# Graph-attention and ternary-FFN kernel: edge keys in half-size blocks in two buffers, mask tables set and read back in pieces, one tile's moments on ScalarE

## The chip, the cores and the metric

The kernel runs on one core of one Trainium2 chip. The metric is the device time of one execution in microseconds (us). Runs of a kernel are compared by their median; the profile shows one execution of its own.

## What is computed

The input is 384 nodes of 1024 features, and a list of 12672 edges with a type each. Cut to what matters here:

```python
x = x + gnn(_layernorm(x), edges, types)      # graph attention, 16 heads of 64
x = x + ffn(_layernorm(x))                    # 1024 -> 4096 -> 1024, ternary weights

# gnn: two projections in a row for each of q, k, v, then masked attention
q2 = ((h @ wq.T + bq) @ wiq.T + biq)          # k2 and v2 in the same way
mask = jnp.full((384, 384), -jnp.inf).at[src, dst].set(softplus(w)[type - 1])
attn = softmax(q2 @ k2.T / 8 + mask[None])    # for each head
out = (attn @ v2) @ wo.T + bo

# ffn: Wq = clip(round(W / (mean|W| + eps)), -1, 1) for W1 and W2
out = relu(x @ Wq1.T + b1) @ Wq2.T + b2
```

Where two edges name the same cell of the mask, the later one counts. All values are float32.

## The kernel before

Everything is written out by hand for the five engines, with semaphores; there is no scheduler, and each engine and each DMA queue takes its instructions in program order. Float32 matrices are split into a high and a low part (`_hi`, `_lo`), and each product is three matmuls (`passes`).

**Stages of TensorE.** Normalized rows are transposed (L1007). Stage 1 (`project1`) makes q, k and v: 24 slabs of weights, `s = 3 * i + j`, each with 24 matmuls. ScalarE makes a slab's high part (`split`, L473), VectorE its low part (`split`, L713), in three slots of `raw`, `w_hi` and `w_lo`; SyncE reloads a slot (`fetch_slab`, L270) when its low part is made. The value stage has 8 slabs of 18 matmuls. Then `stage2(i)`, i from 0 to 8: it projects head pair i and attends for pair i - 1. After that come the output projection, the second layer norm and the FFN.

**Mask.** A mask cell is written by position: GpSimd runs 99 indirect DMAs (L395, `CH = 99`), each with 128 edges, in turn over five tables in DRAM (`TABLES = 5`), so that a table gets its next DMA only when the one before it has landed (`scattered[t]`). Before that SyncE sets the tables: table 0 to the diagonal, the others to zero (L245, L247). After that GpSimd reads the five tables back whole (L400), and VectorE lays them over each other for the three tiles of 128 nodes (`make_mask`, L793), before the scores of the first pair (`mask_scores`, L809).

**Cells.** Within one chunk of 128 edges a cell may occur twice. VectorE finds such losers by comparing an edge's key with the keys of the chunk (`compare`, L726, one instruction a chunk), and writes the cell numbers of a block of chunks (L738, `cells_made`), for which the scatters wait. The keys come as a broadcast from DRAM, 16 chunks a block (`CPI = 16`, 1 MB), into one buffer, `key_bc`. SyncE fetches block b when block b - 1 is used up:

```python
                sp.wait_ge(keys_used, b)
                sp.dma_start(key_bc[:, 0:n * P],
```

The wait stands in SyncE's queue behind the slabs of step i, and ahead of those of step i + 1. Blocks 1 to 6 are compared in steps 1 to 6 of stage 1.

**Magnitudes.** The thresholds of the ternary weights need the mean of |W| over 64 slabs. ScalarE adds them up one by one (`magnitudes`, L488) in gaps of the stages: 18 in stage 1, 14 in the value stage, four in each `stage2` from 0 to 7. SyncE loads them into four slots of `stream` (`fetch_gamma`, L263).

**Start.** VectorE takes the moments of the three tiles of x (L701), the scales, the normalized halves (L693) and the low parts of the transposed rows (L743); GpSimd makes the low parts of slabs 0 and 1 (`low_early`, L376), ScalarE waits for the bias `b1c` (`const_in`) before it splits slab 2. GpSimd's maximum over partitions (L403) stands between the read-back and its splits of `stage2` weights (`split_slot`, L411 and L413).

Of the kernel before, what the change touches and what calls it, by code (L numbers as in the profile page):

```python
# [31 lines left out]
P = 128  # L32
# [10 lines left out]
CPI = 16  # L43
TABLES = 5
CPT = -(-CH // TABLES)
CELL_BLOCKS = (0, 4, *range(16, CH, CPI))
# [33 lines left out]
def gnn_ffn_kernel(nc, x, edge_rows, edge_cols, edge_w, w_slabs, biases, bo, ffn_slabs, b1, b2, out):  # L80
# [3 lines left out]
    with ctx:  # L84
# [21 lines left out]
        mv = sb("mv", [P, NT, 2], F32)  # L106
        ln_s = sb("ln_s", [P, 6, NT], F32)
# [32 lines left out]
        table_sb = [zeros, *(sb(f"table_sb{t}", [P, NT, N], F32, edges) for t in range(2, TABLES))]  # L140
# [23 lines left out]
        bank = [ctx.enter_context(nc.psum_tensor(f"bank{i}", [P, 512], F32)) for i in range(8)]  # L164
        v2_of = [v2[:, :, :, 2 * h:2 * h + 2].rearrange("p n a b c -> p n a (b c)") for h in range(2)]
# [3 lines left out]
        key_bc = probs[:, 0:6, :].rearrange("p a b -> p (a b)")  # L169
# [6 lines left out]
        key_out, key_in = sem("key_out"), sem("key_in")  # L176
# [12 lines left out]
        h_made = sem("h_made")  # L189
        gamma_done = sem("gamma_done")  # L190
# [3 lines left out]
        tables_set = sem("tables_set")  # L194
        scattered = [sem(f"scattered{t}") for t in range(TABLES)]
        table_in = [sem(f"table_in{t}") for t in range(TABLES)]
# [31 lines left out]
        def _(sp):  # L228
            sp.dma_start(ew[:], edge_w.partition_broadcast(P)).then_inc(ew_in, 16)
            for n in range(NT):  # L230
                sp.dma_start(xs[:, n], x[n * P:(n + 1) * P]).then_inc(x_in[n], 16)
            sp.dma_start(rows_i[:], edge_rows).then_inc(rows_in, 16)
            sp.dma_start(cols_i[:], edge_cols).then_inc(edges_in, 16)
            sp.dma_start(bias[:], biases).then_inc(const_in, 16)

            sp.wait_ge(key_made, 1)
            sp.dma_start(key_dram.rearrange("(c p) -> c p", p=P), key_rows[:]).then_inc(key_out, 16)
            sp.dma_start(raw[:, 0], w_slabs[0]).then_inc(raw_in[0], 16)
            sp.wait_ge(key_out, 16)
            sp.dma_start(key_bc[:, 0:CPI * P],  # L240
                         key_dram[0:CPI * P].partition_broadcast(P)).then_inc(key_in, 16)
            for j in range(1, 3):
                sp.dma_start(raw[:, j], w_slabs[j]).then_inc(raw_in[j], 16)
            sp.wait_ge(first_made, NT + 1)
            sp.dma_start(tables[0].rearrange("(n p m) o -> p n (m o)", n=NT, p=P), first_table[:]).then_inc(tables_set, 16)  # L245
            for t in range(1, TABLES):
                sp.dma_start(tables[t].rearrange("(n p m) o -> p n (m o)", n=NT, p=P), zeros[:]).then_inc(tables_set, 16)  # L247
            sp.dma_start(b1c[:], b1).then_inc(const_in, 16)

            def fetch_keys(b):  # L250

                n = min(CPI, CH - b * CPI)
                sp.wait_ge(keys_used, b)
                sp.dma_start(key_bc[:, 0:n * P],
                             key_dram[b * CPI * P:(b * CPI + n) * P].partition_broadcast(P)).then_inc(key_in, 16)

# [15 lines left out]
            for i in range(KO):  # L272
                for j in range(3):
                    fetch_slab(3 * i + 3 + j)
                    if j < G_STAGE1[i]:
# [24 lines left out]
            for i in range(1, PAIRS + 1):  # L300
                for j in range(2):
                    fetch_pair(i, j)
                    for _ in range(G_PAIRS // 2):
                        fetch_gamma(next(gammas))
# [36 lines left out]
        def _(pool):  # L341
# [32 lines left out]
            def low_early(j):  # L374
                pool.wait_ge(w_hi_made, j + 1)
                g.tensor_tensor(w_lo[:, j], raw[:, j], w_hi[:, j].bitcast(F32), ALU.subtract).then_inc(w_lo_made, 1)  # L376

            low_early(0)
# [7 lines left out]
            low_early(1)  # L386

            pool.wait_ge(tables_set, 16 * TABLES)
            for c in range(CH):
# [8 lines left out]
            for t, dest in enumerate((mask_n, *table_sb)):  # L398
                pool.wait_ge(scattered[t], 16 * len(range(t, CH, TABLES)))
                g.dma_start(dest[:], tables[t].rearrange("(n p m) o -> p n (m o)", n=NT, p=P)).then_inc(table_in[t], 16)  # L400

            pool.wait_ge(b1_max, 1)
            g.partition_all_reduce(hs[:, 1:2], hs[:, 0:1], P, bass.bass_isa.ReduceOp.max).then_inc(b1_all, 1)  # L403

# [39 lines left out]
        def _(eng):  # L444
# [13 lines left out]

            step(a.activation(ew_s[:, 4], ew_s[:, 0], ACT.Sqrt))
# [7 lines left out]
            a.activation(ew_s[:, 3], ew_s[:, 0], ACT.Exp, scale=-1.0)  # L467

# [7 lines left out]
            split(1)  # L476
            for ko in range(KO):

# [14 lines left out]
            for i in range(KO):  # L493
                for j in range(3):
                    split(3 * i + j + 2)
                    if j < G_STAGE1[i]:
# [14 lines left out]
            def stage2(i):  # L511
# [20 lines left out]
                def gamma():  # L532
                    if project:
# [42 lines left out]
                gamma()  # L576
# [5 lines left out]
                gamma()  # L582
# [8 lines left out]
                gamma()  # L591
# [5 lines left out]
                gamma()  # L597
# [689 lines left out]
```

## Time and profile before

| what | value |
|---|---|
| median of 3 runs | 555.85 us (552.81 to 556.32) |
| the profiled execution: its own time | 556.06 us |
| the profiled execution: span of the trace | 554.0 us |
| mean granted TensorE clock | 0.966 of full speed |
| busy share of the span | PE 87%, VectorE 63%, ScalarE 58%, GpSimd 38% |
| moved by DMA | 113.75 MB, 205 GB/s over the span |

The profile gives starts in us from the beginning of the span. The profiled execution's own time is 2.06 us above its span. A row in square brackets says how long an engine was idle before an instruction, and what ended that. "issue" is idle time with no cause that the profile shows. PE is TensorE, DVE VectorE, ACT ScalarE, POOL GpSimd, SP SyncE.

### The profile page before, as it was taken

Reading aid. Unit: us, or ns where it says so; the run is one execution under the profiler, and the core shown is the slowest. Engines: PE = TensorE matmul, PEld = TensorE weight load, DVE = VectorE, ACT = ScalarE, POOL = GpSimd, SP = SyncE. Lnnn points to the kernel's source line nnn. Section 1 sums busy time; section 2 is a strip of 40 time slices with the busy share of each in tenths; the row PEclk is TensorE's granted clock in tenths of the full one; section 3 lists DMA queues with packets and bytes.
Section 4 is the critical chain, followed back from the end, with each engine's and each line's share of the span. In section 5 each row is a group of like instructions: output and inputs, shape, how many; then the busy total and the mean of one; then the engine's idle time right before and its main releaser. Section 6 shows DMA issues by size and latency. Waiting matters only on the chain.

```text
span 554.0 us, 8037 instructions
## 1 busy us (share of the span) xinstructions
PE 481.0 (87%) x2610; PEld 370.3 (67%) x2610; DVE 347.5 (63%) x751; ACT 320.7 (58%) x548; POOL 212.4 (38%) x175
## 2 busy tenths in 40 slices
PE   0699978798999478889889989968999999999992
PEld 1699978798888366777678768856555555555550
DVE  5576655555324677777777876897556556556552
ACT  5245454337676356778777865315756756756740
POOL 4767777777776133424243343731000000000001
PEclk9799989988999969999999999989999999999997
DMA  6976576756999906353645437111755665656713
GB/s 222 350 250 241 216 289 265 299 197 248 340 382 322 396 18 228 123 190 146 227 142 194 159 117 264 51 64 59 240 196 188 219 200 188 221 194 192 221 41 114
DMA packets 35796, 113.75 MB, mean 205 GB/s; under 512 B 7030, under 2 KB 9404, under 8 KB 35004
## 3 DMA queue, kind: packets, MB, share of 16 engines
q1 hardware_dynamic: 31884, 110.46, 56.1%
q0 software_dynamic: 3888, 3.01, 1.8%
q8 instruction: 11, 0.18, 0.1%
q14 instruction: 13, 0.11, 0.1%
HBM read 108.82 MB, written 4.62 MB: 205 GB/s over the span
## 4 chain that ended last, share of the span: by engine, by line
PE 37%; DMA 18%; DVE 18%; issue 9%; POOL 7%; ACT 7%; SPq 2%; POOLq 0%; DVEq 0%
PE bank L1188 15%; PE bank L1222 15%; DMA mask_table<-value,cell 14%; POOL mask_table L395 7%; DVE probs L818 4%; DVE pT_lo L825 3%; DVE probs L809 2%; DMA table_sb<-mask_table 2%; DMA mask_table<-zeros 2%; PE bank L1012 2%; ACT probs L539 2%; PE bank L1014 2%; PE bank L1013 2%; DVE pv_whole L835 1%; DVE hT_lo L844 1%
## 5 line engine op out<-in xcount | busy, mean ns | idle before, releaser
L395 POOL DMA_INDIRECT mask_table<-value,cell x99 | 111.8, 1129 | 37.4 <-issue 23.5
L924 DVE SCALAR_TENSOR_TENSOR tern<-stream,thr,sgn 128x1024 f16<-128x1024 f32 x64 | 83.6, 1347 | 20.6 <-PE bank L1222 20.4
L488 ACT ACTIVATE stream<-stream 128x1024 f32<-128x1024 f32 x64 | 67.5, 1056 | 49.8 <-DMA stream<-in_ffn_slabs 49.4
L1188 PE MATMUL bank<-h_hi,tern 128*128 128x384 f16 (+2 forms) x272 | 83.6, 317 | 1.8 <-DVE h_lo L944 1.8
L1188 PE MATMUL bank<-h_lo,tern 128*128 128x384 f16 (+2 forms) x272 | 83.6, 317 | 0.0
L1012 PE MATMUL bank<-hT_hi,w_hi 128*128 128x384 f32 x192 | 67.9, 354 | 14.4 <-DVE w_lo L713 9.4
L612 ACT ACTIVATE sgn<-stream,thr 128x1024 f16<-128x1024 f32 x64 | 69.6, 1133 | 0.0
L1013 PE MATMUL bank<-hT_lo,w_hi 128*128 128x384 f32 x192 | 67.3, 351 | 0.0
L1014 PE MATMUL bank<-hT_hi,w_lo 128*128 128x384 f32 x192 | 67.1, 349 | 0.0
L439 POOL TENSOR_TENSOR xs<-xs,raw 128x512 f32<-128x512 f32 x2 | 2.5, 1267 | 162.7 <-ACT raw L653 162.7
L1222 PE MATMUL bank<-tern,act_hi 128*128 128x512 f16 x192 | 57.3, 379 | 1.1 <-DVE act_lo L977 1.1
L1222 PE MATMUL bank<-tern,act_lo 128*128 128x512 f16 x192 | 57.3, 379 | 0.0
L713 DVE TENSOR_TENSOR w_lo<-raw,w_hi 128x1024 fp32r<-128x1024 f32 x32 | 39.1, 1221 | 27.5 <-ACT w_hi L473 27.5
L637 ACT ACTIVATE act<-bank,b1s,hs 128x384 f32<-128x384 f32 x32 | 21.5, 670 | 58.1 <-PE bank L1188 58.1
L1012 PEld LDWEIGHTS bank<-hT_hi,w_hi 128*128 128x128 f32 x192 | 38.5, 200 | 16.4 <-DVE w_lo L713 11.1
L1012 PE MATMUL bank<-qkv_hi,w_hi 128*128 128x384 f32 x128 | 47.9, 374 | 0.0
L473 ACT ACTIVATE w_hi<-raw 128x1024 fp32r<-128x1024 f32 x34 | 35.8, 1053 | 19.3 <-PE bank L1014 7.6
L977 DVE TENSOR_TENSOR act_lo<-act,act_hi 128x384 f16<-128x384 f32 x32 | 17.8, 558 | 46.4 <-ACT act_hi L641 46.4
L411 POOL CAST w_hi<-raw 128x1024 fp32r<-128x1024 f32 x15 | 16.0, 1067 | 74.3 <-PE bank L1014 74.3
L539 ACT ACTIVATE probs<-probs,sm 128x384 f32<-128x384 f32 x48 | 29.4, 612 | 25.4 <-DVE sm L809 25.1
L1013 PE MATMUL bank<-qkv_lo,w_hi 128*128 128x384 f32 x128 | 43.9, 343 | 0.0
L1014 PE MATMUL bank<-qkv_hi,w_lo 128*128 128x384 f32 x128 | 43.8, 342 | 0.0
(146 smaller groups left out, 999.2 us busy)
## 6 DMA issues: line engine op xcount, KB each, us to landing
stream<-in_ffn_slabs SPq DMA_DIRECT2D x128, 512.0 KB, 4.4
raw<-in_w_slabs SPq DMA_DIRECT2D x56, 512.0 KB, 5.5
probs<-key_scratch SPq DMA_DIRECT2D x6, 1024.0 KB, 4.8
mask_table<-zeros SPq DMA_DIRECT2D x4, 576.0 KB, 11.2
table_sb<-mask_table POOLq DMA_DIRECT2D x3, 576.0 KB, 9.0
mask_table<-value,cell POOLq DMA_INDIRECT x99, 5.0
xs<-in_x SPq DMA_DIRECT2D x3, 512.0 KB, 4.9
out<-xs SPq DMA_DIRECT2D x6, 256.0 KB, 2.2
```

Source lines behind the costliest of these rows:

```text
L395: g.indirect_dma_start(out=tables[t], out_offset=bass.IndirectOffsetOnAxis(ap=cell[:, c:c + 1], axis=0), in_=value[:, c:c + 1], in_offset= ...
L473: a.activation(w_hi[:, s % 3], raw[:, s % 3], ACT.Copy).then_inc(w_hi_made, 1)
L488: a.activation(stream[:, g % 4], stream[:, g % 4], ACT.Abs, accum_out=gacc[:, g:g + 1]).then_inc(gamma_done, 1)
L539: a.activation(probs[:, k], probs[:, k], ACT.Exp, bias=sm[:, 0, k:k + 1], scale=-1.0, accum_out=sm[:, 2, k:k + 1]).then_inc(exped, 1)
L612: a.activation(sgn[:, m, u], stream[:, 2 * m + u], ACT.Sign, bias=thr[:, m:m + 1]).then_inc(sgn_made, 1)
L713: v.tensor_tensor(w_lo[:, s % 3], raw[:, s % 3], w_hi[:, s % 3].bitcast(F32), ALU.subtract).then_inc(w_lo_made, 1)
L924: v.scalar_tensor_tensor(out=tern[:, m, u], in0=stream[:, 2 * m + u], scalar=thr[:, m:m + 1], in1=sgn[:, m, u], op0=ALU.is_gt, op1=ALU.min ...
L1012: t_.matmul(outp, l_hi, r_hi, start=first, stop=False)
L1013: t_.matmul(outp, l_hi, r_lo, start=False, stop=False)
L1014: return t_.matmul(outp, l_lo, r_hi, start=False, stop=last)
L1188: ins = t_.matmul(bank[BANK_HID + u][:, at], tern[:, 0, u, ko * P:(ko + 1) * P], h[:, ko, at], start=(ko == 0 and part == 0), stop=(ko == ...
L1222: ins = t_.matmul(bank[BANK_Y + 2 * n + c][:], (act_hi, act_lo)[part][:, u, n * P:(n + 1) * P], tern[:, 1, u, c * 512:(c + 1) * 512], star ...
```

## The change

- A block of keys has 8 chunks instead of 16, and there are two buffers with a semaphore each. There are 13 blocks; SyncE fetches block i + 2 at the end of step i, and waits for block i to be used, not i + 1. Block i + 1 is compared in step i of stage 1, blocks 9 to 12 in the value stage.
- Each table has a semaphore of its own when it is set, and its first scatter waits for that one alone.
- SyncE reads the tables back, in 15 DMAs: tile by tile, five tables each. They go to `hT_hi` and `hT_lo`, which stage 1 has left. The reads stand behind the loads for pair 1 and ahead of those for pair 2 in SyncE's queue. `make_mask` for a tile stands right before the first scores of that tile.
- ScalarE takes the moments of tile 0 of x, with two sums; VectorE takes those of tiles 1 and 2.
- Slabs 0 and 1 are loaded earlier; VectorE makes the low part of slab 1; the first projection runs its 16 matmuls with `w_hi` first, and then 8 with `w_lo`.
- Magnitudes are dealt anew: 27 in stage 1, 12 in the value stage, 4 in `stage2(0)`, 3 in each of `stage2(1)` to `stage2(7)`.
- The maximum over partitions stands in GpSimd's queue behind the splits for pair 4.

```diff
-CPI = 16
+CPI = 8
+BLOCKS = -(-CH // CPI)
-COMPARED = (range(0, 5), range(5, 11), range(11, 16))
+COMPARED = (range(0, 3), range(3, 6), range(6, 8))
-G_STAGE1, G_VALUES, G_PAIRS = (1, 3, 2, 3, 2, 3, 2, 2), (2, 2, 2, 2, 2, 2, 1, 1), 4
+G_STAGE1, G_VALUES, G_PAIRS = (2, 4, 4, 4, 4, 3, 3, 3), (2, 1, 2, 1, 2, 1, 2, 1), (4, 3, 3, 3, 3, 3, 3, 3)
...
+        table_sb = [part[:, NT * u:NT * (u + 1)].bitcast(F32) for part in (hT_hi, hT_lo) for u in range(2)]
+        key_bc = [flat_probs[:, u * CPI * P:(u + 1) * CPI * P] for u in range(2)]
...
             sp.dma_start(rows_i[:], edge_rows).then_inc(rows_in, 16)
+            sp.dma_start(raw[:, 0], w_slabs[0]).then_inc(raw_in[0], 16)
             sp.dma_start(cols_i[:], edge_cols).then_inc(edges_in, 16)
             sp.dma_start(bias[:], biases).then_inc(const_in, 16)
+            sp.dma_start(raw[:, 1], w_slabs[1]).then_inc(raw_in[1], 16)
             sp.wait_ge(key_made, 1)
             sp.dma_start(key_dram.rearrange("(c p) -> c p", p=P), key_rows[:]).then_inc(key_out, 16)
+            def fetch_keys(b):
+                n = min(CPI, CH - b * CPI)
+                wait(sp, keys_used, b - 1)
+                sp.dma_start(key_bc[b % 2][:, 0:n * P],
...
+            sp.wait_ge(first_made, NT + 1)
+            for t in range(2):
+                set_table(t)
             sp.wait_ge(key_out, 16)
+            fetch_keys(0)
+            sp.dma_start(raw[:, 2], w_slabs[2]).then_inc(raw_in[2], 16)
+            for t in range(2, TABLES):
+                set_table(t)
+            fetch_keys(1)
             sp.dma_start(b1c[:], b1).then_inc(const_in, 16)
...
-                if 0 <= i < CH // CPI:
-                    fetch_keys(i + 1)
+                fetch_keys(i + 2)
             for k in range(KO - 1):
+                if k % 2 == 0 and KO + 2 + k // 2 < BLOCKS:
+                    fetch_keys(KO + 2 + k // 2)
...
+                if i == 1:
+                    sp.wait_ge(slab_done, STAGE1)
+                    for n in range(NT):
+                        for t in (TABLES - 1, *range(TABLES - 1)):
+                            sp.wait_ge(scattered[t], 16 * len(range(t, CH, TABLES)))
+                            sp.dma_start((mask_n, *table_sb)[t][:, n], ...).then_inc(table_in[n], 16)
...
+            pool.wait_ge(h_made, 2 * NT)
+            pool.wait_ge(w_hi_made, 1)
+            g.tensor_tensor(w_lo[:, 0], raw[:, 0], w_hi[:, 0].bitcast(F32), ALU.subtract).then_inc(w_lo_made, 1)
...
-            low_early(1)
-            pool.wait_ge(tables_set, 16 * TABLES)
...
+                else:
+                    pool.wait_ge(tables_set[t], 16)
...
+                if i == 4:
+                    pool.wait_ge(b1_max, 1)
+                    g.partition_all_reduce(hs[:, 1:2], hs[:, 0:1], P, bass.bass_isa.ReduceOp.max).then_inc(b1_all, 1)
...
+                a.activation(stream[:, 3], xs[:, 0], ACT.Copy, accum_out=sums[:, 0:1]).then_inc(moments, 1)
...
+                a.activation(stream[:, 3], xs[:, 0], ACT.Square, bias=sums[:, 1:2],
+                             accum_out=sums[:, 2:3]).then_inc(moments, 1)
...
+            dve.wait_ge(w_lo_made, 1)
+            split(1)
+            split(2)
             compare(0, range(0, 4))
-            dve.wait_ge(w_lo_made, 2)
-            split(2)
...
+                if s == 1:
+                    compare(1, COMPARED[0])
+                compare(s // 3 + 1, COMPARED[s % 3])
...
+                if KO + 1 + k // 2 < BLOCKS:
+                    compare(KO + 1 + k // 2, (range(0, 4), range(4, CPI))[k % 2])
...
+                        if p == 0:
+                            if k % 2 == 0:
+                                make_mask(k // 2)
+                            dve.wait_ge(mask_made[k // 2], 1)
...
+            def project_first():
+                out_at = bank[BANK_PROJ][:, 0:N]
+                for ko in range(KO):
+                    pe.wait_ge(w_hi_made, 1)
+                    pe.wait_ge(ln_lo, ko + 1)
+                    w = slice(ko * P, (ko + 1) * P)
+                    t_.matmul(out_at, w_hi[:, 0, w], hT_hi[:, ko], start=ko == 0, stop=False)
+                    t_.matmul(out_at, w_hi[:, 0, w], hT_lo[:, ko], start=False, stop=False)
+                pe.wait_ge(w_lo_made, 1)
...
```

## Rows read from the trace of the kernel before

**Rows 1.** The chain that ended last, in time: start, length, what.

```profile
19.11 10.01 DMA mask_table<-zeros
...
62.57 2.74 DMA mask_table<-value,cell
...
172.41 6.70 DMA mask_table<-value,cell
180.15 10.15 DMA table_sb<-mask_table
```

**Rows 2.** Timeline of POOL: start, length, instruction, idle before it.

```profile
30.03 1.31 POOL L395 DMA_INDIRECT mask_table<-value,cell  x1 [5.43 <-DMA mask_table<-zeros]
...
97.24 1.64 POOL L395 DMA_INDIRECT mask_table<-value,cell  x1 [0.30 <-issue]
...
104.97 0.97 POOL L395 DMA_INDIRECT mask_table<-value,cell  x1 [0.30 <-DMA mask_table<-value,cell]
...
172.41 1.36 POOL L395 DMA_INDIRECT mask_table<-value,cell  x1 [0.30 <-issue]
```

**Rows 3.** Timeline of DVE, from the comparisons to the first scores.

```profile
82.99 0.35 DVE L726 SCALAR_TENSOR_TENSOR probs<-probs,key_col,later 128x128 f32<-128x128 f32 x1
...
83.65 0.18 DVE L738 SCALAR_TENSOR_TENSOR cell<-later_n,key_col 128x16 int32<-128x16 f32 x1
...
96.83 1.21 DVE L713 TENSOR_TENSOR w_lo<-raw,w_hi 128x1024 fp32r<-128x1024 f32 x1
...
192.34 1.83 DVE L793 COPY_PREDICATED mask_n<-table_sb 128x384 f32<-128x384 int32 x3
...
196.39 0.55 DVE L809 CUSTOM_DVE_ANT_0 probs<-bank,mask_n 128x384 f32<-128x384 f32 x1
```

**Rows 4.** Windows: stretch, length, busy time (instructions) by engine, clock, DMA share, GB/s.

```profile
60.00:80.00 20.00, 16.85 (x95) 16.21 (x95) 12.71 (x50) 10.70 (x18) 15.79 (x14) 0.99 0.66 259
...
140.00:160.00 20.00, 20.00 (x88) 16.28 (x87) 6.47 (x6) 15.40 (x25) 14.92 (x15) 1.00 0.98 359
```

**Rows 5.** Timeline of the SP queue around one reload of the keys.

```profile
83.64 0.33 SPq L254 DMA_DIRECT2D probs<-key_scratch  x1
84.02 0.43 SPq L270 DMA_DIRECT2D raw<-in_w_slabs  x1
```

**Rows 6.** Timeline of PE: the first projection, the last value matmul, a matmul of one pair.

```profile
22.79 0.66 PE L1012 MATMUL bank<-hT_hi,w_hi 128*128 128x384 f32 x1 [4.94 <-DVE hT_lo L743]
...
173.63 0.39 PE L1014 MATMUL bank<-w_hi,qkv_lo 128*128 128x512 f32 x1
...
267.36 0.34 PE L1135 MATMUL bank<-pT_lo,v 128*128 128x384 f32 x1
...
287.57 0.45 PE L1012 MATMUL bank<-qkv_hi,w_hi 128*128 128x384 f32 x1
```

**Rows 7.** Timeline of ACT: one split at the start, and the end of one pair.

```profile
29.33 1.06 ACT L473 ACTIVATE w_hi<-raw 128x1024 fp32r<-128x1024 f32 x1 [4.69 <-DMA b1c<-in_b]
...
267.16 1.05 ACT L488 ACTIVATE stream<-stream 128x1024 f32<-128x1024 f32 x1
268.32 0.49 ACT L556 ACTIVATE pv_tail<-bank 64x384 f32<-64x384 f32 x1
```

**Rows 8.** DMA issues of the page: transfer, queue, count, KB, median us to landing.

```profile
out<-xs SPq DMA_DIRECT2D x6, 256.0 KB, 2.2
```

**Rows 9.** Timeline of POOL in `stage2`.

```profile
190.18 0.38 POOL L403 PARTITION_ALL_REDUCE hs<-hs  x1 [9.29 <-issue]
...
198.88 2.37 POOL L413 TENSOR_TENSOR w_lo<-raw,w_hi 128x1024 fp32r<-128x1024 f32 x1 [7.01 <-issue]
...
249.73 2.39 POOL L413 TENSOR_TENSOR w_lo<-raw,w_hi 128x1024 fp32r<-128x1024 f32 x1
...
267.90 2.40 POOL L413 TENSOR_TENSOR w_lo<-raw,w_hi 128x1024 fp32r<-128x1024 f32 x1
277.85 1.04 POOL L411 CAST w_hi<-raw 128x1024 fp32r<-128x1024 f32 x1 [7.55 <-PE bank L1014]
```

More of the change, by code:

```diff
@@ L175, in gnn_ffn_kernel @@
         raw_in = [sem(f"raw_in{j}") for j in range(3)]
-        key_out, key_in = sem("key_out"), sem("key_in")
+        key_out, key_in = sem("key_out"), [sem(f"key_in{u}") for u in range(2)]
         gamma_in = [sem(f"gamma_in{u}") for u in range(4)]
@@ L189, in gnn_ffn_kernel @@
         h_made = sem("h_made")
+        moments, moments_made = sem("moments"), sem("moments_made")
         gamma_done = sem("gamma_done")
@@ L193, in gnn_ffn_kernel @@
         first_cells = sem("first_cells")
-        tables_set = sem("tables_set")
+        tables_set = [sem(f"tables_set{t}") for t in range(TABLES)]
         scattered = [sem(f"scattered{t}") for t in range(TABLES)]
-        table_in = [sem(f"table_in{t}") for t in range(TABLES)]
+        table_in = [sem(f"table_in{n}") for n in range(NT)]
         mask_made = [sem(f"mask_made{n}") for n in range(NT)]
@@ L302, in _ @@
                     fetch_pair(i, j)
-                    for _ in range(G_PAIRS // 2):
-                        fetch_gamma(next(gammas))
+                    if i <= PAIRS:
+                        for _ in range((G_PAIRS[i - 1] + 1 - j) // 2):
+                            fetch_gamma(next(gammas))
+                if i == 1:
[3 more added lines that the diff above has]
+                            sp.wait_ge(scattered[t], 16 * len(range(t, CH, TABLES)))
+                            sp.dma_start((mask_n, *table_sb)[t][:, n],
+                                         tables[t][n * P * N:(n + 1) * P * N].rearrange("(p m) o -> p (m o)", p=P)
+                                         ).then_inc(table_in[n], 16)
             for k in range(3, KO):
@@ L475, in _ @@
             split(0)
-            split(1)
+            a.activation(ew_s[:, 3], ew_s[:, 0], ACT.Exp, scale=-1.0)
             for ko in range(KO):
+                if ko == KO // 2:
+                    split(1)
                 eng.wait_ge(ln_turned, ko + 1)
@@ L495, in _ @@
                     split(3 * i + j + 2)
-                    if j < G_STAGE1[i]:
+                    for _ in range((G_STAGE1[i] + 2 - j) // 3):
                         magnitudes()
@@ L694, in normalized @@
                                 ALU.mult).then_inc(made, 1)
-            for n in range(NT):
+            for n in range(1, NT):
                 if n == NT - 1:
@@ L716, in compare @@
             def compare(b, chunks):
-                first, n = b * CPI, min(CPI, CH - b * CPI)
+                first, n, keys = b * CPI, min(CPI, CH - b * CPI), key_bc[b % 2]
                 chunks = range(chunks[0], min(chunks[-1] + 1, n))
@@ L907, in stage2 @@
                     pv_out(p, 1)
-            stage2(0)
-            for n in range(NT):
-                make_mask(n)
-            for i in range(1, PAIRS + 1):
+            for i in range(PAIRS + 1):
                 stage2(i)
@@ L1025, in project @@
                     ins.then_inc(slab_done, 1)
+            def project_first():
[7 more added lines that the diff above has]
+                pe.wait_ge(w_lo_made, 1)
+                for ko in range(KO):
+                    ins = t_.matmul(out_at, w_lo[:, 0, ko * P:(ko + 1) * P], hT_hi[:, ko], start=False,
+                                    stop=ko == KO - 1)
+                ins.then_inc(slab_done, 1)
             def project1(i, j):
@@ L1029, in project1 @@
                 pe.wait_ge(w_lo_made, i * 3 + j + 1)
-                project(j, j, hT_hi, hT_lo, range(KO), isinstance(i, int) and j == 0)
-            for j in range(3):
+                project(j, j, hT_hi, hT_lo, range(KO))
+            project_first()
+            for j in range(1, 3):
                 project1(0, j)
```

77 lines of the change are left out of this document (32 added, 45 removed).

## The prediction

> **What bounds the kernel now.** I read the chain of waits first, since busy shares are a mean over stages with different limits. From 19 to 196 us it doesn't run through TensorE, though that is the busiest engine. It runs through the mask: setting the tables until 29.1, the scatters on GpSimd, the landing of the last scatter (6.70), the read-back (10.15 for its last DMA), the mask copies [rows 1]. So the second view is GpSimd's timeline. Scatter 0 starts at 30.03 and scatter 98 at 172.41: 98 steps of 1.453 us. An undisturbed step is 0.97 + 0.30 = 1.27 [rows 2]; some take 1.64 + 0.30, as the one at 97.24, beside which VectorE makes a low part at 96.83 [rows 2, 3]. From the last scatter's start to the first scores, at 196.39, pass 23.98 us [rows 2, 3].
>
> The second chain is TensorE's. It starts the first projection at 22.79 and ends the value stage at 174.0 [rows 6]. In windows of stage 1 it runs 95 matmuls in 20 us, busy 16.85 [rows 4]: 0.177 each, 4.2 us a slab without stalls. The loss is at the keys. Block 3's cells are made at 83.65, SyncE fetches the next block at 83.64, when the last comparison is over, and a weight slab only behind it, at 84.02 [rows 3, 5]. The whole queue waits for the comparisons, once in four steps of 16 us. Yet both chains end near 174, and the mask then takes 22 us more. So a gain on TensorE's chain alone is worth nothing here; the mask's chain must get shorter.
>
> **The change part by part.** Every term is at the first scores of pair 0 or behind them, against the span of 554.0.
>
> *Keys.* Two buffers take the wait out: step i's fetch of block i + 2 needs block i, compared a step before. TensorE can go at 4.2 us a slab, and I count nothing for it. What is late next is whether cells are made early enough, for TensorE now paces them at 8 chunks in three slabs, 12.6 us, while eight scatters take 11.6. Worked out: slab 2 can't start before about 29.4 (next part). Slab 22 then ends at 29.4 + 21 x 4.2 = 117.6, and block 8's cells are made some 4 us later (ScalarE's and VectorE's parts of the slab, then two comparisons), at 121.6. If scatter 0 starts at 31.0, scatter 64 is due at 31.0 + 64 x 1.453 = 124.0. The margin is 2.4 us; later blocks, at 8.4 us each in the value stage, have more. The value stage would end at 29.4 + 22 x 4.2 + 8 x 4.2 = 155.4, and `stage2(0)`, 9 us, at 165: 15 us ahead of the mask.
>
> *Start.* Tables with semaphores of their own free scatter 0 from the last table's landing (29.1). But VectorE now makes the low parts of slabs 1 and 2 ahead of the first comparison, and ScalarE's split of slab 2 waits for `b1c`, the last transfer of the start: 29.33 before [rows 7]. The bytes ahead of `b1c` are the same. SyncE's queue, though, no longer stands still until the keys are made, with two slabs queued early; I take `b1c` 2.5 us earlier, at 26.8 (between 25 and 29.3). Then 1.06 for the split, 1.21 for the low part, 4 x 0.35 for comparisons, 0.18 for the cells [rows 3, 7] and 0.35 for the waits between: scatter 0 at 31.0, +1.0 (-0.8 to +3.5). ScalarE's moments and the earlier first projection end in this same wait, so nothing for them: tile 0's moments add two passes as long as a magnitude, 1.05 each [rows 7], and three small steps, about 3 us, to ScalarE, which would wait for the variances anyway. Without that cover the cost is that 3 us, and `b1c` covers this too.
>
> *Steps.* As many scatters meet as many low parts as before, so 98 x 1.453 stays: +0.5, for the magnitudes moved into stage 1. A step there loads 3 slabs, 4 magnitudes and a half block, 8 x 0.524 MB in 12.6 us, 333 GB/s; from 140 to 160 the DMAs moved 359 GB/s and TensorE was busy for all 20 us [rows 4]. Bounds: -2 if the last scatters, behind the value stage, meet no low parts; +6 if block 8 and DMA waits stretch them.
>
> *Read-back.* It replaces 23.98 us. By then every other load has been made, and SyncE itself stands in the wait. A scatter in a quiet stretch lands after 2.74 instead of 6.70 [rows 1]. Only one table's 0.2 MB of tile 0 is still to be read; the nearest row is a store of 256 KB, 2.2 us [rows 8], plus 0.4 to issue. Four mask copies take 4 x 0.61 = 2.4 [rows 3]. With 1.2 for waits between: 9.0. The upper bound has the landing of before: 6.7 + 4 + 2.4 = 13.1. Term: -15.0 (-16 to -11). The Trainium skill, "DMA: Bandwidth & Descriptors", section Measured, says to batch DMAs to 1 MiB or more, and gives a fixed cost of about 2.0 us each; that speaks against 15 reads of 0.2 MB for five of 0.6. By its formula one such read takes an estimated 2.45 us, as the store's row has it, and the reads overlap, so I leave the term.
>
> What waits behind: on SyncE, pair 2's slabs and the magnitudes of pair 0's attention stand behind 10 more reads, some 5 us of issue; ScalarE needs the first such slab only about 2 us after the first scores, and mask tile 1 is due then too. On VectorE, the eight copies of tiles 1 and 2 (4.9 us) move from ahead of the scores into pair 0: +2.0, between 0 (all beside TensorE's work) and 4.9; I take under half, as tile 1's fall while TensorE still makes the pair's first transposes.
>
> *Magnitudes in the pairs.* At a pair's end ScalarE runs one for 1.05 at 267.16, and `pv_tail` follows at 268.32, though its last matmul ended at 267.36 + 0.34 = 267.70 [rows 6, 7]. Without it `pv_tail` starts 0.59 earlier, and the chain of the pair runs through it. Seven pairs lose one: -4.1 (0 if something else takes its place). The nine added in stage 1 fall where ScalarE is idle.
>
> *Maximum over partitions.* GpSimd idled 9.29 before it and 7.01 behind its next instruction [rows 9], beside nothing that waited. Behind the splits for pair 4 it does matter: these end at 267.90 + 2.40 = 270.30 in the old times, so 270.3 + 9.3 + 0.4 + 1.0 + 7.0 + 2.4 = 290.4 for the next low part, and TensorE needs that at 287.57 [rows 6, 9]: 2.9 late, once. If the idle time was due to the full DMAs at 180, it hides. +1.0 (0 to 2.9). The Trainium skill, "GPSIMD Engine Reference", section Instruction dispatch, gives about 6 us for the first call of freshly loaded code; by that (estimate) the low part would be ready at 287.2 and the term is 0. The row is longer, so I keep 1.0.
>
> Sum: 1.0 + 0.5 - 15.0 + 2.0 - 4.1 + 1.0 = -14.6. The span becomes 539.4; with the 2.06 of the profiled execution (556.06 to 554.0) it is 541.5. The median of the runs, 555.85, lies 0.2 from that execution.
>
> **The rivals.**
>
> *Cells hold up the scatters.* If the loads of stage 1 can't keep 333 GB/s beside the scatters, each slab is slower: at 300 GB/s a step takes 14.0, four such steps bring block 8 5.6 later, 3.2 past its margin; with the start's bound, 2.5, it is 547. For it: a margin of 2.4 us. Against: 359 GB/s in the value stage.
>
> *The read-back stays slow.* If tile-wise reads land as the old ones did, the tail is 6.7 + 10.15 + 2.4 = 19.3, a gain of 4.7; all mask copies in the pair cost 4.9, and ScalarE waits 3 for its first magnitudes behind the reads: 1.0 + 0.5 - 4.7 + 4.9 - 4.1 + 1.0 + 3 = +1.6, 557.7. The change would then not do what it says. Against: the old reads ran while the DMAs were full.
>
> *Slower: the five tables' turn.* A table takes its next scatter only when the last has landed. A turn is 5 x 1.453 = 7.27 us, and the last landing took 6.70 under load [rows 1]. If the denser loads of stage 1 push landings past the turn, every step grows. The gain is gone at 14.6 / 98 = 0.149 a step, that is landings of 5 x 1.602 = 8.0 us; at 9 us it is (1.8 - 1.453) x 98 = +34, net 575. Against: at 359 GB/s in rows 4 the scatters kept their pace.
>
> *All bounds kind.* -0.8 - 2 - 16 + 1.4 - 4.1 = -21.5: 534.6.
>
> **How the numbers follow.** The sum has 0.62, cells 0.15, kind bounds 0.08, slow read-back 0.08, the tables' turn 0.07. This kernel's runs differ by 0.6%, so 1% (5.6 us) is about what can be told from no change. Faster by over 1% means under 550.3: 0.62 + 0.15 + 0.08 = 0.85; within 1%: 0.08; slower: 0.07. The range runs from 534 to 550: it holds the sum with its bounds, cells and most of the kind bounds, and leaves out the last two cases.
>
> **What would show it.** Right: no key fetch in SyncE's queue ahead of late slabs; the value stage over by about 156 and TensorE idle until about 182; scatter 0 near 31, scatter 98 near 174; first scores 9 us behind it; pairs of 17.6 us, not 18.17 (249.73 to 267.90 [rows 9]). Wrong: GpSimd idle for cells around scatter 64; scatters that wait for landings; ScalarE idle for a magnitude in pair 0; a gap on TensorE in `stage2(5)` behind the maximum. The forecast fails most easily at the start of the scatters and at the pace of the steps, since every us there counts in full.

## The result and the profile after

| what | before | after |
|---|---|---|
| median of 7 runs | 555.82 us (552.81 to 557.54) | 549.69 us (547.68 to 552.02) |
| the profiled execution: its span | 554.0 us | 547.7 us |
| ratio of after to before | | 0.9886, 95% interval 0.9855 to 0.9917 |

The change takes 6.1 us off where 14.3 were forecast. A pair is measured here from its first masked scores on VectorE (L845, L809 before) to those of the next. Times in us, from the two traces:

| stretch | before | after | difference | forecast |
|---|---|---|---|---|
| up to the first scores of pair 0 | 196.39 | 182.71 | -13.68 | -13.5 |
| pair 0 | 19.71 | 25.66 | +5.95 | +1.4 |
| pairs 1 to 6, the maximum in pair 4 | 109.06 | 110.26 | +1.20 | -2.5 |
| the rest of the span | 228.84 | 229.07 | +0.23 | 0 |
| sum | 554.0 | 547.7 | -6.3 | -14.6 |

So the mask's chain ended when it was forecast to, and pair 0, with the gain of the other pairs that didn't come, took more than half of the forecast back.

**Up to the first scores.** The page's groups of instructions (line, engine, what, count; busy us, mean ns; idle us before, and what ended it), the scatters, before and then after:

```profile
L395 POOL DMA_INDIRECT mask_table<-value,cell x99 | 111.8, 1129 | 37.4 <-issue 23.5 <-DMA mask_table<-value,cell 8.5 <-DMA mask_table<-zeros 5.4
```

```profile
L414 POOL DMA_INDIRECT mask_table<-value,cell x99 | 103.2, 1043 | 48.6 <-issue 31.1 <-DVE cell L768 8.8 <-DMA mask_table<-value,cell 8.7
```

And GpSimd's timeline after (start, length, instruction, idle before it), which answers to [rows 2]:

```profile
30.81 1.30 POOL L414 DMA_INDIRECT mask_table<-value,cell  x1 [7.55 <-issue]
...
122.01 0.97 POOL L414 DMA_INDIRECT mask_table<-value,cell  x1 [2.27 <-DVE cell L768]
...
134.98 0.98 POOL L414 DMA_INDIRECT mask_table<-value,cell  x1 [2.88 <-DVE cell L768]
...
174.06 0.97 POOL L414 DMA_INDIRECT mask_table<-value,cell  x1 [0.57 <-issue]
```

ScalarE's split of slab 2 starts at 26.24 (forecast 26.8, [rows 7]), scatter 0 at 30.81 (forecast 31.0), the last scatter at 174.06 (forecast 174), the first scores 8.65 later (forecast 9.0). But the 98 steps reach their forecast by two errors that cancel: the scatters are shorter by 8.6 us in sum (28 of the 99 took over 1.1 us before, 13 after), and GpSimd waits 8.8 us for cells, which it never did before. The waits are ahead of scatters 64, 72, 80 and 88, for blocks 8 to 11, in and just ahead of the value stage. Block 8's cells are written from 121.07 to 121.24, as early as the prediction had them (121.6). But GpSimd is ready for them at 119.74, not at 124.0, since its scatters were shorter. The reason for the later waits stands in SyncE's queue in the value stage, which answers to [rows 5]:

```profile
121.44 0.43 SPq L281 DMA_DIRECT2D raw<-in_w_slabs  x1
...
122.86 0.48 SPq L281 DMA_DIRECT2D raw<-in_w_slabs  x1
...
134.04 0.33 SPq L254 DMA_DIRECT2D probs<-key_scratch  x1
134.41 0.43 SPq L281 DMA_DIRECT2D raw<-in_w_slabs  x1
```

The key fetch stands ahead of that step's slab and waits for the comparisons of the step before, so two slabs go out every 13 us, where TensorE could take two in 8.4. It is the same kind of wait that the change took out of stage 1. The last value matmul starts at 163.90 [rows 6], not near 155.

**Pair 0.** VectorE's timeline, which goes on where [rows 3] end, and ScalarE's below it:

```profile
182.71 0.56 DVE L845 CUSTOM_DVE_ANT_0 probs<-bank,mask_n 128x384 f32<-128x384 f32 x1
...
185.18 1.22 DVE L827 COPY_PREDICATED mask_n<-hT_hi 128x384 f32<-128x384 int32 x2
186.43 1.22 DVE L827 COPY_PREDICATED mask_n<-hT_lo 128x384 f32<-128x384 int32 x2
...
194.99 1.22 DVE L827 COPY_PREDICATED mask_n<-hT_hi 128x384 f32<-128x384 int32 x2
196.24 1.22 DVE L827 COPY_PREDICATED mask_n<-hT_lo 128x384 f32<-128x384 int32 x2
...
208.37 0.54 DVE L845 CUSTOM_DVE_ANT_0 probs<-bank,mask_n 128x384 f32<-128x384 f32 x1
```

```profile
189.69 1.06 ACT L517 ACTIVATE stream<-stream 128x1024 f32<-128x1024 f32 x1 [5.07 <-DMA stream<-in_ffn_slabs]
...
190.75 0.60 ACT L568 ACTIVATE probs<-probs,sm 128x384 f32<-128x384 f32 x1
```

The copies of tiles 1 and 2 take 2.4 us a tile between scores. ScalarE, which takes its instructions in order, waits 5.07 us for a magnitude whose load stands behind 15 reads and a slab, and takes the exponentials of tile 1 only behind it, at 190.75, some 2.5 us after their scores. Either could be the 4.5 us beyond the forecast; the experiments try each by itself.

**A later pair.** GpSimd's timeline, then ScalarE's and VectorE's, around the end of pair 1:

```profile
223.80 2.40 POOL L425 TENSOR_TENSOR w_lo<-raw,w_hi 128x1024 fp32r<-128x1024 f32 x1
```

```profile
223.61 0.49 ACT L585 ACTIVATE pv_tail<-bank 64x384 f32<-64x384 f32 x1 [0.46 <-PE bank L1182]
```

```profile
225.34 1.27 DVE L880 TENSOR_TENSOR hT_lo<-pv_whole,hT_hi 64x384 fp32r<-64x384 f32 x1 [0.59 <-ACT hT_hi L592]
226.53 0.54 DVE L845 CUSTOM_DVE_ANT_0 probs<-bank,mask_n 128x384 f32<-128x384 f32 x1
...
228.90 0.56 DVE L880 TENSOR_TENSOR hT_lo<-pv_whole,hT_hi 64x384 fp32r<-64x384 f32 x1
```

And VectorE's before, at the end of the pair that [rows 7] and [rows 9] show:

```profile
270.04 0.67 DVE L844 TENSOR_TENSOR hT_lo<-pv_whole,hT_hi 64x384 fp32r<-64x384 f32 x1 [0.59 <-ACT hT_hi L563]
```

The pairs stay at 18.17 us (18.10 to 18.18 but for the one behind the maximum). `pv_tail` does start at once now (223.61, when the matmul before it ends), so the magnitude is out of the way. The gain is lost one step further: VectorE's low half of `hT` (L880) takes 1.27 us here and 0.56 for the other half, and it ends at 226.61, 0.41 behind GpSimd's low part (226.20). In the trace of before the same instruction took 0.67 and ended at 270.71, also 0.41 behind GpSimd's low part of [rows 9], which ends at 270.30. So GpSimd already set this point, and an earlier `pv_tail` only makes VectorE wait longer.

**The maximum over partitions**, GpSimd after, which answers to [rows 9]:

```profile
251.21 0.38 POOL L434 PARTITION_ALL_REDUCE hs<-hs  x1 [6.84 <-issue]
...
260.11 2.35 POOL L425 TENSOR_TENSOR w_lo<-raw,w_hi 128x1024 fp32r<-128x1024 f32 x1 [7.16 <-issue]
```

TensorE then waits 1.80 us for this low part, and that pair takes 19.50 us instead of 18.17.

### The profile page after: what moved, and what is told of

Read it like the earlier page. It is cut to its first block, busy times and chain, and to the rows that moved or that the text cites. A ratio compares the mean times of both kernels' runs of the same rounds, so it can differ in the third digit from the quotient of the medians.

```text
span 547.7 us, 8074 instructions
## 1 busy us (share of the span) xinstructions
PE 480.7 (88%) x2610; PEld 369.8 (68%) x2610; DVE 353.2 (64%) x755; ACT 325.1 (59%) x555; POOL 198.7 (36%) x169
## 4 chain that ended last, share of the span: by engine, by line
PE 55%; DVE 17%; DMA 11%; ACT 6%; issue 5%; SPq 2%; POOL 1%; POOLq 0%; DVEq 0%
PE bank L1235 15%; PE bank L1269 15%; PE bank L1045 7%; PE bank L1046 7%; PE bank L1047 7%; DMA stream<-in_ffn_slabs 5%; DVE probs L854 4%; DMA mask_table<-value,cell 3%; DVE pT_lo L861 3%; ACT probs L568 2%; DMA b1c<-in_b 2%; DVE hT_lo L880 2%; PE bank L1182 2%; DVE probs L845 2%; DVE pv_whole L871 1%
## 5 line engine op out<-in xcount | busy, mean ns | idle before, releaser
L414 POOL DMA_INDIRECT mask_table<-value,cell x99 | 103.2, 1043 | 48.6 <-issue 31.1
L743 DVE TENSOR_TENSOR w_lo<-raw,w_hi 128x1024 fp32r<-128x1024 f32 x33 | 40.5, 1227 | 39.2 <-ACT w_hi L501 39.2
L1045 PE MATMUL bank<-hT_hi,w_hi 128*128 128x384 f32 x184 | 62.2, 338 | 2.4 <-DVE w_lo L743 2.4
L1046 PE MATMUL bank<-hT_lo,w_hi 128*128 128x384 f32 x184 | 62.0, 337 | 0.0
L1047 PE MATMUL bank<-hT_hi,w_lo 128*128 128x384 f32 x184 | 62.0, 337 | 0.0
L1047 PE MATMUL bank<-qkv_hi,w_lo 128*128 128x384 f32 x128 | 44.9, 350 | 0.0
L1235 PEld LDWEIGHTS bank<-h_hi,tern 128*128 128x128 f16 x272 | 26.6, 98 | 19.0 <-DVE h_lo L977 1.7
```

What stands on the lines that cost most here:

```text
L743: v.tensor_tensor(w_lo[:, s % 3], raw[:, s % 3], w_hi[:, s % 3].bitcast(F32), ALU.subtract).then_inc(w_lo_made, 1)
L1045: t_.matmul(outp, l_hi, r_hi, start=first, stop=False)
L1046: t_.matmul(outp, l_hi, r_lo, start=False, stop=False)
L1047: return t_.matmul(outp, l_lo, r_hi, start=False, stop=last)
L1235: ins = t_.matmul(bank[BANK_HID + u][:, at], tern[:, 0, u, ko * P:(ko + 1) * P], h[:, ko, at], start=(ko == 0 and part == 0), stop=(ko == ...
```

## The experiments

Each is the changed kernel with the edit shown. Ratios are against the kernel before.

**1. Reads behind pair 2's loads.** Is it the loads that make pair 0 long?

```diff
-                if i == 1:
+                if i == 2:
                     sp.wait_ge(slab_done, STAGE1)
```

> Edit: SyncE reads the tables back behind pair 2's slabs and pair 0's three magnitudes instead of ahead of them. Theory 1 (pair 0 is long because ScalarE waits 5.07 us for a magnitude that stands behind 15 reads): that wait goes, pair 0 takes 21 us instead of 25.66, time about 545. Theory 2 (the mask copies of tiles 1 and 2 on VectorE make pair 0 long): pair 0 stays above 24 us, time 549 to 550. The first scores stay at 182.7 in both.

Measured: 557.48 us, ratio 1.0037 (1.0003 to 1.0071). Pair 0 took 25.41, as theory 2 has it. But both theories missed the first scores, which came at 190.48, not 182.7, and with them the time. SyncE now waits for slots that `stage2(0)` frees late, and issues the first read at 179.80 instead of 174.41 (its queue, then VectorE and GpSimd in pair 0):

```profile
175.88 0.33 SPq L304 DMA_DIRECT2D raw<-in_w_slabs  x1
...
179.80 0.35 SPq L324 DMA_DIRECT2D hT_lo<-mask_table  x1
```

```profile
199.96 3.41 DVE L827 COPY_PREDICATED mask_n<-hT_hi 128x384 f32<-128x384 int32 x2
203.41 1.20 DVE L827 COPY_PREDICATED mask_n<-hT_lo 128x384 f32<-128x384 int32 x2
```

```profile
199.91 2.40 POOL L425 TENSOR_TENSOR w_lo<-raw,w_hi 128x1024 fp32r<-128x1024 f32 x1
```

ScalarE waits for no magnitude in this pair 0, and the pair is as long as with that wait. Two mask copies that take 1.22 elsewhere take 3.41, beside GpSimd's low part. That speaks for the copies, but TensorE's granted clock was also low here (0.64 of full speed on the mean from 190 to 198 us, behind 10.9 us of idle time), so that had to be taken apart.

**2. Fewer mask copies, with and without the late loads.** Two runs; the second has experiment 1's order as well, in which the magnitudes' loads aren't late. Both leave out the merge of three tables for tiles 1 and 2.

```diff
-                for t in range(1, TABLES):
+                for t in range(1 if n == 0 else TABLES - 1, TABLES):
```

> Edit: the changed kernel with the read-back where it has it (ahead of pair 2's loads), and one mask copy each for tiles 1 and 2 instead of four: the merge of three tables is left out for two tiles. Theory 1 (mask copies and the late magnitudes lie beside each other in the first half of pair 0, so either alone makes it long): pair 0 between 22.5 and 24.5 us, only tile 2's copies, 1.85 us, off 25.66. Theory 2 (the copies alone make it long): 20 to 21.5 as in the run without late loads. Theory 3 (the loads alone): it stays at 25.66.

> Edit: the read-back behind pair 2's loads as in the run before, and mask tiles 1 and 2 get one mask copy each instead of four, so the merge of three tables is left out for two tiles. Theory 1 (with the magnitudes out of the way, VectorE's copies make pair 0 long: 2.43 us for tile 1, 4.65 for tile 2, where GpSimd's low part stands in the way): pair 0 falls from 25.41 us to between 20 and 21.5. Theory 2 (TensorE's lower clock behind its idle time makes the pair long): it stays above 23.5.

Measured, pair 0 by its first scores and those of pair 1: 22.24 us with late loads (547.06 us, one execution), 19.92 without (553.55 us, one execution). VectorE, the run without and then the run with late loads:

```profile
192.41 0.56 DVE L845 CUSTOM_DVE_ANT_0 probs<-bank,mask_n 128x384 f32<-128x384 f32 x1
...
212.33 0.54 DVE L845 CUSTOM_DVE_ANT_0 probs<-bank,mask_n 128x384 f32<-128x384 f32 x1
```

```profile
184.06 0.56 DVE L845 CUSTOM_DVE_ANT_0 probs<-bank,mask_n 128x384 f32<-128x384 f32 x1
...
206.30 0.54 DVE L845 CUSTOM_DVE_ANT_0 probs<-bank,mask_n 128x384 f32<-128x384 f32 x1
```

| pair 0, us | loads early (experiment 1's order) | loads late (the changed kernel's) |
|---|---|---|
| one copy for tiles 1 and 2 | 19.92 | 22.24 |
| four copies | 25.41 | 25.66 |

With neither, pair 0 is as short as before (19.92 to 19.71), and TensorE's clock fell in that run too (0.56 of full speed on the mean from 192 to 200), so the clock isn't the cause. The six copies alone cost 5.5 us, the loads alone 2.3, both 5.7, less than the sum, so in part they lie beside each other. The 5.5 isn't the copies' work alone, which is 3.7: without the late loads two of them run beside GpSimd's low part (the 3.41 above). In the changed kernel, where ScalarE's wait comes first, every two copies take 1.22. There the copies cost 3.4 on top of the loads (25.66 to 22.24), and the loads 0.3 on top of the copies (25.66 to 25.41). Each cell of the table is one trace.

**3. Keys behind the slab in the value stage.**

```diff
-                if k % 2 == 0 and KO + 2 + k // 2 < BLOCKS:
-                    fetch_keys(KO + 2 + k // 2)
                 if k < KO - 3:
                     fetch_slab(STAGE1 + 3 + k)
+                if k % 2 == 1 and KO + 2 + k // 2 < BLOCKS:
+                    fetch_keys(KO + 2 + k // 2)
```

> Edit: in the value stage SyncE fetches a key block one step later and behind that step's slab, so that it no longer stands in a wait for comparisons ahead of slabs and magnitudes. Theory 1 (this wait slowed the value stage, and with it the cells): the value stage ends near 156 instead of 167, GpSimd's waits for cells fall from 8.8 us to about 2.3 (block 8's only), scatter 98 starts near 168, first scores near 176.5, time about 543.5. Theory 2 (a faster value stage only makes scatters meet more low parts of VectorE): scatters go back to a mean of 1.13 us, scatter 98 near 171, time about 547. Theory 3 (the cells are late for another cause): nothing changes, 549.7.

Measured: 545.51 us, ratio 0.9801 (0.9742 to 0.9859). The last value matmul starts at 153.88 instead of 163.90, and no scatter waits for cells. Yet the last one starts at 173.08, only 1.0 earlier. The group of the scatters:

```profile
L414 POOL DMA_INDIRECT mask_table<-value,cell x99 | 106.1, 1072 | 44.7 <-issue 33.0 <-DMA mask_table<-value,cell 11.7
```

The 8.8 us of waits are gone, 2.9 came back as longer scatters, 3.0 as waits for landings in the tables' turn, 1.9 as unnamed idle time. So theory 2 comes nearest for the scatters, though longer ones are only part of what came back; the time lies between its own and theory 1's. The other 1.4 of the 2.3 us at the first scores (180.37) came behind the last scatter, where 7.29 pass instead of 8.65; `stage2(0)` is over by then. By the spans of the profiled executions the run is 2.5 us faster than the changed kernel, by the medians 4.2.

**4. `b1c` early.** Does every us of the start count, as the prediction says?

```diff
             sp.dma_start(bias[:], biases).then_inc(const_in, 16)
+            sp.dma_start(b1c[:], b1).then_inc(const_in, 16)
...
-            sp.dma_start(b1c[:], b1).then_inc(const_in, 16)
```

> Edit: in the changed kernel, SyncE queues the 16 KB of b1c right behind the biases instead of as the last transfer of the start. Theory 1 (every us of the scatters' start counts in full): ScalarE's split of slab 2 starts near 20 instead of 26.2, scatter 0 near 25 instead of 30.8, scatter 98 near 168.5, about 543.8. Theory 2 (the loads of stage 1 keep the DMAs full, so TensorE and with it the cells get no earlier): scatter 0 near 25, but more waits for cells, scatter 98 within 1.5 us of 174, about 549.

Measured: 549.37 us, ratio 0.9884 (0.986 to 0.9908): nothing. ScalarE, and GpSimd:

```profile
19.85 1.06 ACT L501 ACTIVATE w_hi<-raw 128x1024 fp32r<-128x1024 f32 x1 [1.39 <-DMA raw<-in_w_slabs]
...
29.20 1.06 ACT L517 ACTIVATE stream<-stream 128x1024 f32<-128x1024 f32 x1 [8.29 <-DMA stream<-in_ffn_slabs]
...
30.72 1.04 ACT L501 ACTIVATE w_hi<-raw 128x1024 fp32r<-128x1024 f32 x1
```

```profile
24.78 1.30 POOL L414 DMA_INDIRECT mask_table<-value,cell  x1 [0.98 <-POOL value L404]
...
122.25 0.97 POOL L414 DMA_INDIRECT mask_table<-value,cell  x1 [2.27 <-DVE cell L768]
```

Slab 2 is split 6.4 us earlier and scatter 0 starts 6.0 earlier, but slab 3 is split at 30.72 (30.23 in the changed kernel), behind a magnitude that lands late. Block 8's first scatter starts at 122.25 (122.01), the last one at 174.58. Theory 2: GpSimd's waits for cells grow from 8.8 to 12.1 us, and block 8's cells set the same time for scatter 64 whether the scatters start late or early. That the pace of stage 1 sets when these cells are made is argued from the windows: the DMA share is 0.90 from 20 to 40 us in both runs, and TensorE is busy for all 20 us from 60 to 80 in both.

**5. Magnitudes undone.**

```diff
-G_STAGE1, G_VALUES, G_PAIRS = (2, 4, 4, 4, 4, 3, 3, 3), (2, 1, 2, 1, 2, 1, 2, 1), (4, 3, 3, 3, 3, 3, 3, 3)
+G_STAGE1, G_VALUES, G_PAIRS = (1, 3, 2, 3, 2, 3, 2, 2), (2, 2, 2, 2, 2, 2, 1, 1), (4, 4, 4, 4, 4, 4, 4, 4)
```

> Edit: the three lists of magnitudes as in the kernel before (four in every pair), all else as in the changed kernel. Theory 1 (the pair's length is pinned where VectorE's low half of hT waits for GpSimd's low part, so the magnitude taken out of seven pairs was worth nothing): pairs stay at 18.18 us, time 549.7 within 1. Theory 2 (the magnitude was worth 0.59 a pair, and something else that changed took it back): pairs of 18.77 us, time 553.8.

Measured: 552.1 us, ratio 0.9923 (0.9895 to 0.995). The pairs are 18.16 to 18.23 us with four magnitudes (the one behind the maximum 19.55): theory 1 for the pairs. The median is 2.4 longer. In the trace, whose span is 3.2 longer (550.9), 3.0 of that lie ahead of pair 1: the last scatter starts at 176.68, with 10.6 us of waits for cells, and pair 0 takes 26.53. The theory had no term for that; it is argued only that the denser magnitudes of the value stage delay its slabs.

**6. Low half behind the next first scores.**

```diff
                 mask_scores(0)
+                pv_out(p - 1, 0)
                 pv_sum(p - 1, 1)
...
                 pv_sum(p, 0)
-                pv_out(p, 0)
                 if i == PAIRS:
+                    pv_out(p, 0)
```

> Edit: VectorE makes the first low half of a pair's hT behind the next pair's first masked scores instead of ahead of them. Theory 1 (this instruction, held for 1.27 us until GpSimd's low part is over, pins the pair): first scores come 0.6 to 1.1 us earlier in each pair, pairs of 17.1 to 17.6 us, time 542 to 546. Theory 2 (the pair's length is set elsewhere, by TensorE's or ScalarE's share): pairs stay at 18.18 us, time 549.7.

Measured: 548.81 us, ratio 0.9862 (0.9801 to 0.9922). VectorE:

```profile
226.53 0.56 DVE L845 CUSTOM_DVE_ANT_0 probs<-bank,mask_n 128x384 f32<-128x384 f32 x1 [0.62 <-PE bank L1155]
...
244.32 0.56 DVE L845 CUSTOM_DVE_ANT_0 probs<-bank,mask_n 128x384 f32<-128x384 f32 x1 [0.62 <-PE bank L1155]
```

The first scores now wait for TensorE alone, and four of the pairs take 17.57 to 17.79 us: 0.4 to 0.6 less, at the low end of theory 1 or just under it, so the pin was real. The time gains less, and stays above theory 1's: pairs 3 and 4 take 16.87 and 21.17, 2.6 more than two of 17.7, since the delay by the maximum grew, and the first scores of pair 0 come 0.9 later, for a cause that isn't shown.

**7. The maximum early again**, right behind the scatters, as in the kernel before.

> Edit: GpSimd's maximum over partitions stands right behind the scatters again, all else as in the changed kernel. Theory 1 (behind pair 4's splits it delays a low part that TensorE waits for): the one pair of 19.5 us becomes 18.18, the time falls by 1.3; the idle time around the maximum moves to 175 to 190 us, where TensorE waits for no low part. Theory 2 (code loading there delays pair 1's split, which TensorE needs): the 1.3 comes back in pair 0 or 1.

Measured: 550.43 us, one execution. No pair is longer than 18.20 any more, but pair 0 takes 27.55 instead of 25.66. Theory 2: the low part behind the maximum starts at 191.97 after 10.17 us of idle time, and the next one, at 195.54, falls on tile 2's copies (4.06 us for two). By this one execution the place is worth nothing either way in the changed kernel.

**8. Combined**, edits 1, 3, 6 and 7 together.

> Edit: keys behind the slabs, read-back behind pair 2's loads, maximum right behind the scatters, first low half behind the next pair's first scores, together. With the value stage over early, pair 2's loads should be done before the last scatter, so the read-back isn't late. Theory 1 (VectorE's mask copies hold pair 0): pair 0 stays at 24 to 25.5 us, pairs of 17.7, no longer pair behind the maximum: 549.7 - 4.2 - 3.1 - 1.3 - 0.5 = about 540.6. Theory 2 (the late magnitudes hold it): pair 0 at 21 to 22 us, about 537.5.

Measured: 546.54 us, ratio 0.9828 (0.9781 to 0.9875). The pairs do what was expected (17.57 to 17.78, none longer), and pair 0, at 25.92, is held by the copies, as theory 1 has it: ScalarE waits for no magnitude, and two copies of tile 2 take 4.06 us. The first scores, at 182.71, are no earlier than in the changed kernel, and the time is 6 us above theory 1's: the last scatter starts at 173.40, but the tail behind it takes 9.31 us, not the 7.29 of experiment 3. Two of the copies ahead of the scores run beside GpSimd's maximum and its next split and take 1.89 instead of 1.22; the rest of the longer tail stays open.

**9. A fourth magnitude in the combined kernel**, with the lists of experiment 5.

> Edit: the combined run (pairs of 17.76 us, low half behind the next scores, no quarters) with the lists of magnitudes of the kernel before, four in every pair. Theory 1 (once the low half no longer pins the pair, a fourth magnitude delays pv_tail and costs its 0.59 us): pairs of 18.3 us. Theory 2 (the fourth magnitude ends beside other work): pairs stay at 17.76.

Measured: pairs of 17.61 to 17.80 (546.71 us, one execution). Theory 2: even with the pin gone, the magnitude costs a pair nothing.

**10. Quarters.** The combined kernel, with GpSimd's low part in four instructions.

```diff
-                g.tensor_tensor(w_lo[:, slot], raw[:, slot], w_hi[:, slot].bitcast(F32), ...)
+                for q in range(4):
+                    at = slice(q * D // 4, (q + 1) * D // 4)
+                    ins = g.tensor_tensor(w_lo[:, slot, at], raw[:, slot, at], w_hi[:, slot, at].bitcast(F32), ...)
+                ins.then_inc(pool_lo, 1)
```

> Edit: as the combined one, and GpSimd makes each low part for the pairs in four quarters of 256 columns. Theory 1 (VectorE's copies and normalisations wait for the whole of GpSimd's 2.4 us instruction): VectorE's instructions of 1.3 and 3.4 us there fall to under 1.0, pairs shorten by 0.3 to 0.9 us, pair 0 by 2: about 534 to 537. Theory 2 (VectorE gets in between no better, and GpSimd's part only takes longer): as the combined one.

Measured: 541.12 us, ratio 0.973 (0.968 to 0.978). GpSimd, then VectorE in the same pair and the next:

```profile
222.09 3.20 POOL L429 TENSOR_TENSOR w_lo<-raw,w_hi 128x256 fp32r<-128x256 f32 x4
```

```profile
223.66 0.56 DVE L847 CUSTOM_DVE_ANT_0 probs<-bank,mask_n 128x384 f32<-128x384 f32 x1 [0.62 <-PE bank L1157]
...
224.15 0.55 DVE L882 TENSOR_TENSOR hT_lo<-pv_whole,hT_hi 64x384 fp32r<-64x384 f32 x1
...
234.89 0.87 DVE L856 TENSOR_SCALAR probs<-probs,sm 128x384 f32<-128x384 f32 x1
...
240.78 0.56 DVE L847 CUSTOM_DVE_ANT_0 probs<-bank,mask_n 128x384 f32<-128x384 f32 x1 [0.62 <-PE bank L1157]
```

GpSimd takes 3.20 us instead of 2.40, and VectorE gets in between: its low half takes 0.55 inside that stretch, the normalisation at 234.89 0.87 where it took 1.31 at 236.16 in the changed kernel. Four of the pairs behind pair 0 fall to 17.12 to 17.17 (17.76 in the combined run), the others take 17.45 and 17.71, and pair 0 24.05. Theory 1, with the time above its range.

**11. The same with `b1c` early, and with the maximum late.**

> Edit: b1c early in the run with the quarters as well (keys behind slabs, read-back behind pair 2's loads, maximum early, low half behind the scores, quarters: 541.1). Theory 1: scatter 98 near 167, time about 535.5. Theory 2 (loads hold stage 1): scatter 98 within 1.5 us of 172.5, 540 to 541.

> Edit: as the one before, but GpSimd's maximum over partitions behind pair 4's splits as in the changed kernel. Theory 1 (wherever it stands it costs the same two waits for code): pair 0 falls from 24 us to 22 to 23, the pair behind the maximum grows from 17.1 to 18.5 to 20, time within 1 us of the one before. Theory 2 (in pair 0 the wait is hidden by the mask copies): 1.5 to 3 us slower than the one before.

Measured: 540.73 us, ratio 0.9739 (0.9715 to 0.9764), and 542.97, ratio 0.9778 (0.9744 to 0.9811). With `b1c` early the last scatter starts at 169.78 instead of 171.98, between the two theories. The profiled execution, the fastest of its four, keeps that gain (span 536.9 against 539.3), but the median gains 0.4, which these runs can't tell from nothing: what the early `b1c` is worth here stays open. With the maximum late, pair 0 is no shorter (24.58 to 24.35), and pairs 3 and 4 take 16.67 and 22.20, 4.6 more than two of 17.13: theory 2. Beside pair 0's copies the maximum is hidden, behind pair 4's splits it isn't. The version with the quarters and the maximum early, with `b1c` early or not, beats both kernels: 541 us.

## Why the prediction was wrong

**Right:** the start (forecast +1.0, measured +0.8), the read-back (8.65 us from the last scatter, forecast 9.0), the maximum in pair 4 (forecast +1.0, measured +1.3). The mask's chain ended 13.68 us earlier, as forecast to 0.2. **Right by luck:** the steps as a sum. "As many scatters meet as many low parts as before" didn't hold, for the mean scatter fell from 1.129 to 1.043 us, and the waits for cells took that back. The time, 549.69, lies inside the range, but at its upper end. The prediction's sum with the upper bound of the copies (4.9) and the bound of 0 for the magnitudes comes to 548.5; these two bounds come nearer to the measured time than the rival of the cells (547), whose reason didn't hold.

**The step that failed first: "I take under half" of the copies of tiles 1 and 2, and ScalarE "needs the first such slab only about 2 us after the first scores".** The term of +2.0 was mis-sized, and its bound of 4.9 too low: pair 0 grew by 5.95. The copies were counted as work moved beside other work. But VectorE takes its queue in order, and in the first half of pair 0 the next scores stand right behind the copies. The late magnitudes were seen and priced at nothing. By experiment 2 the six copies cost 3.4 us on top of the late loads and 5.5 without them, when they also fall on GpSimd's low part. The late loads cost 2.3 alone and 0.3 on top of the copies. So either alone makes pair 0 long, and the 5.7 of both has no fixed share for each.

**The second: "Magnitudes in the pairs", -4.1, measured 0.** The shorter wait for `pv_tail` was real, but "the chain of the pair runs through it" was wrong: it runs through GpSimd's low part, which holds VectorE's low half, in the trace of before too. The term's own bound, "0 if something else takes its place", is what came. Experiments 5 and 9 show that a fourth magnitude costs nothing with the pin or without it, and 6 and 10 that the pin costs 0.4 to 0.6 us a pair, with the normalisation 1.0.

**Two claims that failed without a price.** "Later blocks, at 8.4 us each in the value stage, have more" margin: they had none, as the key wait came back there. The prediction named "no key fetch in SyncE's queue ahead of late slabs" as a sign of being right, and didn't read the line of the change that puts one there. And "every us there counts in full" of the start: experiment 4 moved it by 6.0 us for nothing. The rival of held-up cells named the right wait, but not its reason, which was loads that can't keep up: from 60 to 80 us the DMAs moved 368 GB/s. And experiment 3 shows what the wait was worth: without it longer scatters, waits in the tables' turn and unnamed idle time give back all but 1 us of the scatters' time.

Three of the prediction's signs of being wrong came: GpSimd idle for cells at scatter 64, ScalarE idle for a magnitude in pair 0, and a gap on TensorE behind the maximum. Two slips of its sums change nothing in the forecast. In "all bounds kind" no term gives the +1.4; with 0 for the copies and the maximum it is -22.9, or 533.2 us, just outside the range. And 290.4 less 287.57 is 2.8, not 2.9.

The Trainium skill, "SBUF — State Buffer", section Who interferes with whom, says that a VectorE instruction with two inputs in SBUF can be fully blocked by a GpSimd instruction that reads SBUF, until that is over. The 1.27 against 0.56 us, and the 0.55 once GpSimd's part came in quarters, agree.

## What to carry to other kernels

A wait that is shortened is worth what lies between it and the next one that ends there: before a gain of 0.6 us is multiplied by seven, list what else ends at that place, on every engine, and look for instructions there that take longer than their kind. Work moved from ahead of a stage into it is free only on an engine that the stage doesn't run through; lay the moved instructions into that engine's queue, one by one, and against the instructions of other engines that can hold them up. And a queue's order has to be read for each stage by itself: the same fetch stood in the right place in stage 1 and in the wrong one in the next.

## What was not expected of the hardware

VectorE's copies, normalisations and subtractions in SBUF stand still for the rest of a GpSimd subtraction of 128x1024: a normalisation of 0.42 became 1.31 us, two copies of 1.22 together took 3.41 and 4.06. Four GpSimd instructions of a quarter each cost up to 0.8 us more in sum and took part of that away: the 1.31 became 0.87, and the 4.06 of the combined run 2.44. Around its maximum over partitions GpSimd was idle twice with no cause in the trace, 6.84 and 7.16 us behind pair 4's splits, 6.15 and 7.93 right behind the scatters in the combined run. Why is not shown.
